# First stage of a two-layer metaformer kernel: GpSimd negates the means and adds epsilon, and VectorE evicts every fourth chunk

## The chip, the cores and the metric

The kernel runs on one core of a Trainium2 chip. The metric is the device time of one execution, in microseconds (us). The kernel before was timed three times: median 3791.55 us, lowest 3790.15, highest 3794.19.

## The reference, cut to what matters

The program computes two layers, each a mixer and a feed-forward part, on an image batch x of 32 x 128 channels x 32 x 32. The change touches only the first thing done to x:

```python
def _ln_c(v, eps=1e-6):
    m = jnp.mean(v, axis=1, keepdims=True)      # over the 128 channels of a pixel
    s = jnp.var(v, axis=1, keepdims=True)
    return (v - m) / jnp.sqrt(s + eps)

x = x + _L0_conv_ref(_ln_c(x), ...)             # starts with mean and variance of each
                                                # channel over all pixels (batch norm)
```

So the first stage must give every pixel normalised over its channels, and then the mean and variance of each channel over all 32768 pixels. What follows (a recurrent network over 1024 positions, a mixture of experts, a row-wise convolution, a second recurrence) is not touched.

## The kernel before, in words

Each engine runs its own list of instructions in the order in which they are written; semaphores join them. The first stage cuts x into 64 chunks of 512 pixels (`CHUNKS`), channels on the partitions, and passes every chunk t through these steps; u = t % 4 names the buffer:

1. SyncE loads the chunk (256 KB) into `XS[:, u]`, four chunks ahead.
2. TensorE, `tokens` (L820): four 128x128 transposes into `bank[u]`, so that pixels lie on the partitions.
3. VectorE, `over_channels`: four `bn_stats` (L595), then for chunk t-6 the statistics over pixels (`over_tokens`, one `bn_stats`, L610), then four `bn_aggr` (L601) that give mean and variance in `MVX`, then `MX0 = -mean` (L604) and `VX = var + eps` (L605).
4. GpSimd, `deviations`: `RX = VX ** -0.5` (L385), `NX = MX0 * RX` (L387).
5. ScalarE, `normed` (L496): four ACTIVATEs, x * RX + NX, into `XT[:, u]`.
6. TensorE, `channels` (L829): four transposes back, into `bank[4 + u]`.
7. ScalarE, `evict` (L502): one copy of 128x512 from PSUM into the resident array X.

`skewed` writes the order on TensorE (tokens of chunk t, then channels of chunk t-4) and on ScalarE (normed of chunk t, then evict of chunk t-3). There are four buffers of each kind: tokens of chunk t+4 waits until chunk t has been normed.

The loops are unrolled by four chunks. VectorE runs chunks 0 to 7 in straight code, then a loop over 8 to 31, one addition of biases (L620), a loop over 32 to 63, and the last six `over_tokens`. GpSimd has three loops: chunks 0 to 31, chunks 32 to 55, 56 to 63. In the middle one each chunk also carries a piece of the convolution weights that GpSimd splits into a high and a low part (L392 `CWH`, L394 `CWL`). After the last `over_tokens` the semaphore `norm_done` stands at 64, and TensorE (L838) and the batch norm go on from there.

`wait_first` is a wait followed by an increment of a counter that no one waits for.

Of the kernel before, what the change touches and what calls it, by code (L numbers as in the profile page):

```python
# [8 lines left out]
ALU = mybir.AluOpType  # L9
# [13 lines left out]
EPS_C, EPS_T, EPS_BN = 1e-6, 1e-5, 1e-5  # L23
# [23 lines left out]
def metaformer(nc, x, w_inT, b_in, w_ihT, b_ih, w_hhT, b_hh, w_outT, b_out, gamma0, beta0,  # L47
# [8 lines left out]
    with ctx:  # L56
        def sb(name, shape, dt=F32):
            return ctx.enter_context(nc.sbuf_tensor(name, shape, dt))

        def sem(name):  # L60
            return ctx.enter_context(nc.semaphore(name))
# [28 lines left out]
        MVX = sb("MVX", [128, 4, 4, 2])  # L90
        VX, MX0, RX, NX = (sb(n, [128, 4, 4]) for n in ("VX", "MX0", "RX", "NX"))
# [40 lines left out]
        bank = [ctx.enter_context(nc.psum_tensor(f"bank{i}", [128, 512], F32)) for i in range(8)]  # L132
# [14 lines left out]
        XF = X[:, :, :].rearrange("p b l -> p (b l)")  # L147
# [12 lines left out]
             "zb_ps", "sh0_ready", "zb_ready", "ys_zero"))  # L160
        eb_zero, quad_ready = sem("eb_zero"), sem("quad_ready")
        bias_ready, pre_open = sem("bias_ready"), sem("pre_open")
        bias_in, cwh_ready = sem("bias_in"), sem("cwh_ready")
        (xin_ready, z_ps, th_ready, inp_ready, pre_ready, tanh_done, h_sb, o_ps, tc_ready, t1_ps, moe_ps,
         mv1_ready, r1_ready, mx_ready, e_ready, g_ready, gq_ready, gt_sb, acc_ps, acc_sb, comb_done, mv2_ready,
         r2_ready, xlt_ready, t23_ps, xl_sb, cc_ready, conv_ps, y_ready, t3c_ready, t4_ps, mv3_ready, r3_ready,
# [12 lines left out]
        stx, mv_own = sem("stx"), sem("mv_own")  # L179
# [27 lines left out]
        sp_waits, pool_waits, dve_waits = sem("sp_waits"), sem("pool_waits"), sem("dve_waits")  # L207

        def wait_first(eng, s, value, count):

            eng.wait_ge(s, value)
            eng.sem_inc(count, 1)
# [29 lines left out]
        CHUNKS = B * L // 512  # L242
# [104 lines left out]
        def _(pool):  # L347
# [33 lines left out]
            def deviations(k, split_from=None):  # L381
                for u in range(4):
                    t = k * 4 + u
                    pool.wait_ge(mvx_ready, t + 1)
                    nc.gpsimd.tensor_tensor(RX[:, u, :], VX[:, u, :], NHALF[:, :], ALU.pow).then_inc(px1, 1)  # L385
                    pool.wait_ge(px1, t + 1)
                    nc.gpsimd.tensor_tensor(NX[:, u, :], MX0[:, u, :], RX[:, u, :], ALU.mult).then_inc(rx_ready, 1)  # L387
                    if split_from is not None:
                        piece = t - 4 * split_from
                        cols = bass.ds(piece * CW_PIECE, CW_PIECE)  # L390
                        raw = XF[:, bass.ds(B * L - TAPS * C + piece * CW_PIECE, CW_PIECE)]
                        nc.gpsimd.tensor_copy(CWH[:, cols], raw).then_inc(cwh_ready, 1)  # L392
                        wait_first(pool, cwh_ready, piece + 1, pool_waits)
                        nc.gpsimd.tensor_tensor(CWL[:, cols], raw, CWH[:, cols], ALU.subtract)  # L394

            with pool.Fori(0, CHUNKS // 8) as k:
                deviations(k)
            pool.wait_ge(w_ld, W_LD)
            with pool.Fori(CHUNKS // 8, CHUNKS // 8 + 6) as k:
                deviations(k, split_from=CHUNKS // 8)  # L400
            with pool.Fori(CHUNKS // 8 + 6, CHUNKS // 4) as k:
                deviations(k)
# [87 lines left out]
        def _(act):  # L490
# [7 lines left out]
                last.then_inc(xt_ready, 1)  # L498

            def evict(t, u):  # L500
                act.wait_ge(tout_ps, t + 1)
                nc.scalar.copy(XF[:, bass.ds((t & (CHUNKS - 1)) * 512, 512)], bank[4 + u][:, :]).then_inc(x_ready, 1)  # L502

            skewed(act, normed, evict, 3)
            act.wait_ge(bias_in, 1)
            act.wait_ge(pre_open, 1)
# [76 lines left out]
        def _(dve):  # L583
# [8 lines left out]
            def over_channels(t, u):  # L592
                dve.wait_ge(tin_ps, t + 1)
                for j in range(4):
                    last = nc.vector.bn_stats(STX[:, u % 2, j, :], bank[u][:, j * 128:(j + 1) * 128])  # L595
                last.then_inc(stx, 1)
                if not isinstance(t, int) or t >= 6:
                    over_tokens(t - 6)
                wait_first(dve, stx, t + 1, dve_waits)
                for j in range(4):  # L600
                    last = nc.vector.bn_aggr(MVX[:, u, j, :], STX[:, u % 2, j, :])  # L601
                last.then_inc(mv_own, 1)
                dve.wait_ge(mv_own, t + 1)
                nc.vector.tensor_scalar(MX0[:, u, :], MVX[:, u, :, 0], -1.0, None, ALU.mult)  # L604
                nc.vector.tensor_scalar(VX[:, u, :], MVX[:, u, :, 1], EPS_C, None, ALU.add).then_inc(mvx_ready, 1)  # L605

            def over_tokens(t):
                at = t & (CHUNKS - 1)
                dve.wait_ge(x_ready, t + 1)
                nc.vector.bn_stats(STAT0[:, bass.ds(at, 1), :].rearrange("p t s -> p (t s)"),  # L610
                                   XF[:, bass.ds(at * 512, 512)]).then_inc(norm_done, 1)

            for t in range(8):
                over_channels(t, t % 4)
            with dve.Fori(2, CHUNKS // 8) as k:
                for u in range(4):
                    over_channels(k * 4 + u, u)
# [3 lines left out]
            with dve.Fori(CHUNKS // 8, CHUNKS // 4) as k:  # L621
                for u in range(4):
                    over_channels(k * 4 + u, u)
            for t in range(CHUNKS - 6, CHUNKS):
                over_tokens(t)

            dve.wait_ge(norm_done, 64)
            nc.vector.bn_aggr(MV0[:, :], STAT0[:, :, :].rearrange("p t s -> p (t s)")).then_inc(mv0_ready, 1)
# [175 lines left out]
        def _(pe):  # L804
# [19 lines left out]
            def channels(t, u):  # L824
                pe.wait_ge(xt_ready, t + 1)
                if not isinstance(t, int) or t >= 4:
                    pe.wait_ge(x_ready, t - 3)
                for j in range(4):
                    last = nc.tensor.transpose(bank[4 + u][:, j * 128:(j + 1) * 128], XT[:, u, j * 128:(j + 1) * 128],  # L829
                                               IDN)  # L830
                last.then_inc(tout_ps, 1)

            skewed(pe, tokens, channels, 4)
            pe.wait_ge(norm_done, 64)
            pe.wait_ge(w_ld, W_LD)
# [8 lines left out]
            for t in range(2):  # L844
                last = mm(bPRE[t][:, 0:128], none, none, start=True, stop=True)  # L845
# [3 lines left out]
            for k in range(KI):  # L849
                last = mm(bank[7][:, k:k + 1], WIN[:, k * 128:(k + 1) * 128], SH0[:, 0:1], start=True, stop=True)  # L850
# [240 lines left out]
```

## Time and profile before

| | us |
|---|---|
| median of three runs | 3791.55 |
| profiled execution, its own time | 3791.35 |
| its span | 3789.3 |
| TensorE busy | 3617.0 |
| VectorE busy | 2458.5 |
| ScalarE busy | 1460.8 |
| GpSimd busy | 1362.4 |

The profiled execution's own time is its span and 2.05 us around it. The busy times are over the whole span; how the first stage is bound can't be read from them. That stage takes the first 139.5 us. The page cuts the span into 40 slices of 94.7 us and gives busy tenths: in the first two, VectorE has 8 and 7, ScalarE 8 and 6, TensorE 6 and 7, GpSimd 6 and 4.

### The profile page before, as it was taken

How to read it: one execution, taken by the hardware profiler on the slowest of the kernel's cores; microseconds unless marked ns; L12 is line 12 of the kernel's file. 1: busy time of each engine (PE TensorE's matmuls, PEld its weight loads, DVE VectorE, ACT ScalarE, POOL GpSimd, SP SyncE). 2: the span in 40 equal slices, each digit the busy share in tenths (PEclk: the TensorE clock that was granted, in tenths of full speed). 3: DMA queues.
4: the chain of work that ended last, by engine and by line, in shares of the span. 5: the costliest groups of instructions: out<-in, count | busy, mean ns of one | idle time of the engine just before them, and what ended most of it. 6: DMA issues, size and time to landing. Idle time of an engine off the chain costs nothing.

```text
span 3789.3 us, 224561 instructions
## 1 busy us (share of the span) xinstructions
PE 3617.0 (95%) x88978; PEld 3037.5 (80%) x88978; DVE 2458.5 (65%) x10716; ACT 1460.8 (39%) x5317; POOL 1362.4 (36%) x3151
## 2 busy tenths in 40 slices
PE   6789999999999999999999999999999999988987
PEld 5678888888888888888888888888888885444444
DVE  8777777777777777777777777777777772111111
ACT  8633333333333333333333333333333332333332
POOL 6424444444444444444444444444444441000000
PEclk8899999999999999999999999999999999999999
DMA  5200000000000000000000000000000001121112
GB/s 172 54 8 12 11 12 11 11 11 11 11 12 11 11 11 11 12 11 11 11 11 11 12 11 11 11 11 11 12 11 11 11 8 37 53 75 53 53 51 61
DMA packets 219010, 90.06 MB, mean 24 GB/s; under 512 B 139952, under 2 KB 205904, under 8 KB 218704
## 3 DMA queue, kind: packets, MB, share of 16 engines
q1 hardware_dynamic: 218832, 87.28, 8.9%
q8 instruction: 161, 2.64, 0.3%
q14 instruction: 17, 0.14, 0.0%
HBM read 53.70 MB, written 33.55 MB: 23 GB/s over the span
## 4 chain that ended last, share of the span: by engine, by line
PE 52%; DVE 14%; issue 13%; POOL 12%; ACT 5%; POOLq 2%; DVEq 1%; ACTq 1%; DMA 0%; SPq 0%
PE bank L877 13%; PE bank L954 6%; PE bank L865 6%; PE bank L1034 6%; PE bank L947 5%; PE bank L1018 5%; PE bank L898 3%; ACT Y L574 3%; POOL CI L423 2%; DVE ACC L688 2%; POOL R L472 2%; POOL R L453 2%; PE bank L1042 2%; PE bank L922 1%; PE bank L931 1%
## 5 line engine op out<-in xcount | busy, mean ns | idle before, releaser
L877 PE MATMUL bank<-WHH,H 128*32 128x128 f32 x32768 | 1097.9, 275 | 34.4 <-DVE H L656 34.3
L877 PEld LDWEIGHTS bank<-WHH,H 128*32 128x32 f32 x32768 | 857.0, 110 | 137.2 <-DVE H L656 88.1
L865 PE MATMUL bank<-WIH,INP 128*32 128x128 f32 x16384 | 635.8, 273 | 1.5 <-DVE INP L705 1.5
L688 DVE SCALAR_TENSOR_TENSOR ACC<-bank,GR,ACC 128x128 f32<-128x128 f32 x1792 | 512.8, 332 | 0.8 <-ACT ACC L528 0.3
L865 PEld LDWEIGHTS bank<-WIH,INP 128*32 128x32 f32 x16384 | 468.9, 110 | 1.9 <-DVE INP L705 1.8
L1034 PEld LDWEIGHTS bank<-Y,VT 128*32 128x32 f32 x8192 | 162.3, 108 | 318.5 <-ACT Y L574 309.3
L545 ACT ACTIVATE EX<-MX 128x1 f32<-128x1 f32 x256 | 75.4, 295 | 832.7 <-DVE MX L737 832.7
L521 ACT ACTIVATE HTOK<-bank 128x128 f32<-128x128 f32 x1024 | 279.4, 273 | 260.6 <-PE bank L877 258.9
L787 DVE TENSOR_SCALAR bank<-INP,SH 128x512 f32<-128x512 f32 x66 | 49.6, 753 | 505.8 <-ACT Y L574 505.8
L574 ACT ACTIVATE Y<-bank 128x32 f32<-128x32 f32 x1024 | 202.6, 198 | 416.9 <-PE bank L1034 416.9
L1042 PE MATMUL bank<-INP 128*32 128x512 bf16 (+1 forms) x4096 | 350.4, 344 | 3.0 <-issue 3.0
L954 PE MATMUL bank<-CCH,CWL 128*128 128x256 f32 x1152 | 349.6, 304 | 2.2 <-DVE LTOK L700 2.2
L954 PE MATMUL bank<-CCH,CWH 128*128 128x256 f32 x1152 | 349.8, 304 | 1.5 <-DVE LTOK L700 1.5
L656 DVE STREAM_TRANSPOSE H<-HTOK 128x128 f32<-128x128 f32 x1024 | 313.7, 306 | 56.9 <-ACT HTOK L521 40.4
L954 PE MATMUL bank<-CCL,CWH 128*128 128x256 f32 x1152 | 338.7, 294 | 0.0
L1034 PE MATMUL bank<-Y,VT 128*32 128x32 f32 x8192 | 276.4, 207 | 57.2 <-issue 4.5
L465 POOL TENSOR_SCALAR V<-MV 128x1 f32<-128x1 f32 x256 | 57.0, 223 | 757.5 <-DVE MV L722 757.5
L510 ACT COPY bank<-BG 128x128 f32<-128x128 f32 x1026 | 276.4, 269 | 38.2 <-PE bank L845 5.8
L898 PE MATMUL bank<-H,WOUT 128*32 128x128 f32 x8192 | 270.6, 273 | 0.8 <-ACT LC L561 0.8
L1018 PE MATMUL bank<-XR,ACC 128*32 128x64 f32 x4032 | 266.7, 354 | 3.1 <-issue 3.1
L451 POOL TENSOR_SCALAR V<-MV 128x1 f32<-128x1 f32 x256 | 57.4, 224 | 488.3 <-DVE MV L667 488.2
L947 PE MATMUL bank<-EWH,TCH 128*128 128x512 f32 x512 | 229.0, 447 | 0.0
(157 smaller groups left out, 7184.4 us busy)
## 6 DMA issues: line engine op xcount, KB each, us to landing
CI<-in_x SPq DMA_DIRECT2D x64, 256.0 KB, 2.6
XR<-in_x SPq DMA_DIRECT2D x32, 512.0 KB, 4.7
lt_rows<-LC SPq DMA_DIRECT2D x256, 64.0 KB, 1.6
XR<-lt_rows SPq DMA_DIRECT2D x32, 512.0 KB, 4.0
out<-X SPq DMA_DIRECT2D x8, 2048.0 KB, 10.0
WHH<-in_w_hhT SPq DMA_DIRECT2D x1, 1024.0 KB
X<-in_conv_w SPq DMA_DIRECT2D x1, 576.0 KB
WIH<-in_w_ihT SPq DMA_DIRECT2D x1, 512.0 KB
```

What stands on the lines that cost most here:

```text
L521: nc.scalar.activation(HTOK[:, :], bPRE[t % 2][:, 0:128], ACT.Tanh).then_inc(tanh_done, 1)
L574: nc.scalar.activation(YS[:, w, :], bank[w // 16][:, (w % 16) * B:(w % 16 + 1) * B], ACT.Sigmoid).then_inc(y2, 1)
L656: nc.vector.transpose(H[:, 1 - s, :, t, :], HTOK[:, :].rearrange("p (k i) -> p k i", k=KH)).then_inc(h_sb, 1)
L688: ins = nc.vector.scalar_tensor_tensor(acc[:, :], src, GR[:, e:e + 1], acc[:, :], ALU.mult, ALU.add)
L865: mm(pre[B * j:B * j + B, 0:128].rearrange("p (k i) -> p k i", k=KH), INP[:, par, k, t * B:(t + 1) * B], of_group(WIH[:, k, :], j), start= ...
L877: last = mm(bPRE[t % 2][B * j:B * j + B, 0:128].rearrange("p (k i) -> p k i", k=KH), H[:, ph, k, pt, :], of_group(WHH[:, k, :], j), start= ...
L898: last = mm(bM[m, 0:TOK], WOUT[:, k, m], H[:, s, k, :, :].rearrange("p s b -> p (s b)"), start=(k == 0), stop=(k == KH - 1), skip_group_ch ...
L947: return mm(EPS_BANKS[h][:, :], tok[:, :], w4[:, 512 * h:512 * h + 512], start=(k == 0), stop=(k == 2))
L954: last = mm(bC[:, 0:2 * TOK].rearrange("p (b w) -> p b w", w=WW), w4[:, at * C:(at + 1) * C], tok[:, half, :, at:at + WW], start=(k == 0), ...
L1018: last = mm(bank[h][m, at:at + PIECE * B].rearrange("p (w b) -> p w b", b=B), FWST[:, m], src, start=False, stop=True, skip_group_check=True)
L1034: last = mm(bank[w // 16][m, (w % 16) * B:(w % 16 + 1) * B], VT[:, m], YS[:, (w - 1) % WW, :], start=False, stop=True, skip_group_check=True)
L1042: mm(bank[6][m, 0:WARM if piece is None else WARM_PIECE], ZERO[:, m], ZERO[:, 0:WARM if piece is None else WARM_PIECE], start=True, stop=True)
```

## The change

Three edits, all in the first stage:

- VectorE no longer computes `MX0` and `VX`. GpSimd does, as two `tensor_scalar` instructions ahead of its power, with a wait on a semaphore of its own (`pvx`) between them and the power. `mvx_ready` is now raised by the last `bn_aggr`, and the wait of VectorE on its own `mv_own` is gone.
- ScalarE no longer evicts the chunks with t % 4 = 3; it only raises `x_ready` in their place. VectorE evicts them (`evict_fourth`), after the `bn_aggr` of chunk t+3, that of chunk 63 after the loops and before the last six `over_tokens`.
- `over_tokens` and `channels` wait for such a chunk on a new semaphore, `xp_ready`.

```diff
@@ def deviations(k, split_from=None): (GpSimd)
-                    pool.wait_ge(mvx_ready, t + 1)
+                    wait_first(pool, mvx_ready, t + 1, pool_waits)
+                    nc.gpsimd.tensor_scalar(MX0[:, u, :], MVX[:, u, :, 0], -1.0, None, ALU.mult)
+                    nc.gpsimd.tensor_scalar(VX[:, u, :], MVX[:, u, :, 1], EPS_C, None, ALU.add).then_inc(pvx, 1)
+                    pool.wait_ge(pvx, t + 1)
                     nc.gpsimd.tensor_tensor(RX[:, u, :], VX[:, u, :], NHALF[:, :], ALU.pow).then_inc(px1, 1)
@@ def evict(t, u): (ScalarE)
+                if u == 3:
+                    act.wait_ge(x_ready, t)
+                    act.sem_inc(x_ready, 1)
+                    return
@@ def over_channels(t, u): (VectorE)
                 if not isinstance(t, int) or t >= 6:
-                    over_tokens(t - 6)
+                    over_tokens(t - 6, (u + 2) % 4)
                 wait_first(dve, stx, t + 1, dve_waits)
                 for j in range(4):
                     last = nc.vector.bn_aggr(MVX[:, u, j, :], STX[:, u % 2, j, :])
-                last.then_inc(mv_own, 1)
-                dve.wait_ge(mv_own, t + 1)
-                nc.vector.tensor_scalar(MX0[:, u, :], MVX[:, u, :, 0], -1.0, None, ALU.mult)
-                nc.vector.tensor_scalar(VX[:, u, :], MVX[:, u, :, 1], EPS_C, None, ALU.add).then_inc(mvx_ready, 1)
+                last.then_inc(mvx_ready, 1)
+                if u == 2 and not (isinstance(t, int) and t < 6):
+                    evict_fourth(t - 3)
+
+            def evict_fourth(t):
+                dve.wait_ge(tout_ps, t + 1)
+                nc.vector.tensor_copy(XF[:, bass.ds((t & (CHUNKS - 1)) * 512, 512)], bank[7][:, :]).then_inc(xp_ready, 4)
 
-            def over_tokens(t):
+            def over_tokens(t, u):
                 at = t & (CHUNKS - 1)
-                dve.wait_ge(x_ready, t + 1)
+                if u == 3:
+                    dve.wait_ge(xp_ready, t + 1)
+                else:
+                    dve.wait_ge(x_ready, t + 1)
...
+            evict_fourth(CHUNKS - 1)
             for t in range(CHUNKS - 6, CHUNKS):
-                over_tokens(t)
+                over_tokens(t, t & 3)
@@ def channels(t, u): (TensorE)
                 if not isinstance(t, int) or t >= 4:
-                    pe.wait_ge(x_ready, t - 3)
+                    if u == 3:
+                        pe.wait_ge(xp_ready, t - 3)
+                    else:
+                        pe.wait_ge(x_ready, t - 3)
```

GpSimd's list in the loop over chunks 32 to 55, one chunk of it, the kernel before first (`HTOK`, `H`, `XR` and other names in such lists and rows are the memory that a tile shares: `XT` lies in `XR`, `XS` in `CI`, the statistics over pixels in `H`):

```order
L384 REGISTER_ALU
L385 TENSOR_TENSOR RX<-VX,NHALF 128x4 [waits mvx_ready]
L387 TENSOR_TENSOR NX<-MX,RX 128x4 [waits px1]
L392 ISA
L392 COPY CWH<-X 128x48
L211 REGISTER_ALU
L394 REGISTER_ALU [waits cwh_ready]
L394 TENSOR_TENSOR CWL<-X,CWH 128x48
```

And with the change:

```order
L211 REGISTER_ALU
L385 TENSOR_SCALAR MX<-MVX 128x4 [waits mvx_ready]
L386 TENSOR_SCALAR VX<-MVX 128x4
L388 TENSOR_TENSOR RX<-VX,NHALF 128x4 [waits pvx]
L390 TENSOR_TENSOR NX<-MX,RX 128x4 [waits px1]
L395 ISA
L395 COPY CWH<-X 128x48
L211 REGISTER_ALU
L397 REGISTER_ALU [waits cwh_ready]
L397 TENSOR_TENSOR CWL<-X,CWH 128x48
```

Two instructions stand ahead of each power, and the power now has a wait of its own ahead of it; the rest of the chunk is as it was.

VectorE's list in the loop over chunks 8 to 31, the chunk with u = 2, before:

```order
L595 BN_STATS STX<-bank 128x6 [waits tin_ps]
L595 BN_STATS STX<-bank 128x6 x3
L609 REGISTER_ALU
L610 REGISTER_ALU [waits x_ready]
L610 ISA
L610 BN_STATS H<-X 128x6
L601 BN_AGGR MVX<-STX 128x2 [waits stx]
L601 BN_AGGR MVX<-STX 128x2 x3
L604 TENSOR_SCALAR MX<-MVX 128x4 [waits mv_own]
L605 TENSOR_SCALAR VX<-MVX 128x4
```

And with the change:

```order
L602 BN_STATS STX<-bank 128x6 [waits tin_ps]
L602 BN_STATS STX<-bank 128x6 x3
L622 REGISTER_ALU
L623 REGISTER_ALU [waits x_ready]
L623 ISA
L623 BN_STATS H<-X 128x6
L608 BN_AGGR MVX<-STX 128x2 [waits stx]
L608 BN_AGGR MVX<-STX 128x2 x3
L615 REGISTER_ALU [waits tout_ps]
L615 REGISTER_ALU
L615 ISA
L615 COPY X<-bank 128x512
```

The pair L604, L605 and its wait are gone from every chunk, and in this one of four the copy from PSUM (L615), with a wait for TensorE (`tout_ps`), stands in their place.

## Rows read from the trace of the kernel before

**Rows 1.** Windows: length, busy and count per engine, PEclk, DMA share, GB/s
```profile
20.00:69.00 49.00, 33.89 (x208) 28.03 (x206) 46.91 (x270) 46.68 (x122) 29.25 (x49) 0.85 0.45 142
69.00:118.00 49.00, 32.90 (x194) 26.09 (x192) 46.57 (x266) 47.02 (x122) 39.16 (x95) 0.83 0.40 129
...
134.00:140.00 6.00, 2.67 (x9) 1.87 (x10) 3.89 (x7) 4.46 (x11) 0.90 (x2) 0.50 0.15 26
```

**Rows 2.** Chain that ended last: start, us, what; one link of first loop
```profile
50.11 0.37 DVE MVX L601 x4
```

**Rows 3.** Timeline, VectorE, first loop: start, us, engine, line, what, idle before
```profile
48.17 0.36 DVE L601 BATCH_NORM_AGGREGATE MVX<-STX 128x2 f32<-128x6 f32 x4
...
48.71 0.88 DVE L595 BATCH_NORM_STATS2 STX<-bank 128x6 f32<-128x128 f32 x4
49.51 0.68 DVE L610 BATCH_NORM_STATS2 H<-X  x1
50.11 0.36 DVE L601 BATCH_NORM_AGGREGATE MVX<-STX 128x2 f32<-128x6 f32 x4
...
52.83 0.89 DVE L595 BATCH_NORM_STATS2 STX<-bank 128x6 f32<-128x128 f32 x4 [0.15 <-issue]
```

**Rows 4.** Timeline, ScalarE, same stretch
```profile
50.21 1.53 ACT L496 ACTIVATE XR<-bank,NX,RX 128x128 f32<-128x128 f32 x4
51.59 0.62 ACT L502 COPY X<-bank 128x512 f32 x1
52.15 1.51 ACT L496 ACTIVATE XR<-bank,NX,RX 128x128 f32<-128x128 f32 x4
```

**Rows 5.** Timeline, GpSimd, first loop
```profile
48.88 1.01 POOL L385 TENSOR_TENSOR RX<-VX,NHALF 128x4 f32<-128x4 f32 x1 [0.65 <-DVE VX L605]
```

**Rows 6.** Timeline, GpSimd, loop that also splits the weights
```profile
78.81 0.31 POOL L394 TENSOR_TENSOR CWL<-X,CWH  x1 [0.25 <-POOL CWH L392]
79.27 1.01 POOL L385 TENSOR_TENSOR RX<-VX,NHALF 128x4 f32<-128x4 f32 x1
...
83.20 1.01 POOL L385 TENSOR_TENSOR RX<-VX,NHALF 128x4 f32<-128x4 f32 x1
84.29 0.20 POOL L387 TENSOR_TENSOR NX<-MX,RX 128x4 f32<-128x4 f32 x1
84.43 0.23 POOL L392 CAST CWH<-X  x1
84.90 0.29 POOL L394 TENSOR_TENSOR CWL<-X,CWH  x1 [0.25 <-POOL CWH L392]
85.15 1.01 POOL L385 TENSOR_TENSOR RX<-VX,NHALF 128x4 f32<-128x4 f32 x1
...
87.36 1.01 POOL L385 TENSOR_TENSOR RX<-VX,NHALF 128x4 f32<-128x4 f32 x1 [0.23 <-DVE VX L605]
```

**Rows 7.** Timeline, GpSimd, chunks 32 and 56
```profile
70.95 1.01 POOL L385 TENSOR_TENSOR RX<-VX,NHALF 128x4 f32<-128x4 f32 x1 [0.89 <-DVE VX L605]
...
119.78 1.01 POOL L385 TENSOR_TENSOR RX<-VX,NHALF 128x4 f32<-128x4 f32 x1 [0.24 <-DVE VX L605]
```

**Rows 8.** Timeline, GpSimd, main loop, the same kind of pair
```profile
173.63 0.22 POOL L470 TENSOR_SCALAR V<-MV 128x1 f32<-128x1 f32 x1
173.94 0.57 POOL L472 TENSOR_TENSOR R<-V,NHALF 128x1 f32<-128x1 f32 x1
```

**Rows 9.** Source L640: a VectorE copy from PSUM, min/median/max
```profile
L640 DVE CAST EWH<-bank x1: 682/682/682, 144.6 to 144.6; 128x512 fp32r<-128x512 f32 x1
```

**Rows 10.** Timeline, all engines, end of the stage
```profile
135.01 1.51 ACT L496 ACTIVATE XR<-bank,NX,RX 128x128 f32<-128x128 f32 x4
...
136.57 1.11 PE L829 MATMUL bank<-IDRW,XR 128*128 128x128 f32 x4 [0.82 <-ACT XR L496]
137.03 2.47 DVE L610 BATCH_NORM_STATS2 H<-X 128x6 f32<-128x512 f32 x4 [1.24 <-ACT X L502]
```

**Rows 11.** Source L387: GpSimd durations, min/median/max
```profile
L387 POOL TENSOR_TENSOR NX<-MX,RX x64: 200/201/203, 7.8 to 134.8; 128x4 f32<-128x4 f32 x64
```

More of the change, by code:

```diff
@@ L162, in metaformer @@
         bias_ready, pre_open = sem("bias_ready"), sem("pre_open")
-        bias_in, cwh_ready = sem("bias_in"), sem("cwh_ready")
+        bias_in, cwh_ready, pvx, xp_ready = (sem(n) for n in ("bias_in", "cwh_ready", "pvx", "xp_ready"))
         (xin_ready, z_ps, th_ready, inp_ready, pre_ready, tanh_done, h_sb, o_ps, tc_ready, t1_ps, moe_ps,
```

## The prediction

> **What bounds the kernel now.** I read the stage in four steps. First the windows over the stage [rows 1]: VectorE and ScalarE are both busy for about 95% of 20 to 118 us (46.9 and 46.7 us of 49), TensorE is not (33.9), and GpSimd goes from 29.3 of 49 in the loop over chunks 8 to 31 to 39.2 of 49 in the loop that also splits the convolution weights, chunks 32 to 55. Then the chain that ended last, to decide between the two busy ones: chunk after chunk it runs through VectorE's bn_aggr [rows 2]. Then VectorE's timeline [rows 3]: a chunk comes every 1.94 us (48.17 to 50.11) with no gap but at the end of the loop body (0.15 us of "issue"; the next bn_stats starts 0.24 us later than elsewhere). So VectorE sets the pace, about 8.0 us for four chunks.
>
> Then the two engines that would be next. ScalarE [rows 4]: four ACTIVATEs take 1.38 us to the start of the copy, the copy 0.56 to the next ACTIVATE, 1.94 in all: it is at the limit too, and only a change that relieves both can speed this stage. GpSimd in the first loop waits 0.65 us in each chunk for VectorE [rows 5]. But in the split loop a chunk costs GpSimd 1.95 us from power to power without any wait (83.20 to 85.15), and the wait is down to 0.23 us once in four chunks (87.36) [rows 6]. At the loop's end the next power starts 0.46 us after the start of the subtraction (78.81 to 79.27), in place of 0.25 (84.90 to 85.15), so four chunks cost it 4 x 1.95 + 0.21 = 8.01 us. From the power of chunk 32 to that of chunk 56 it was 119.78 - 70.95 = 48.83 us [rows 7], 8.14 for four. GpSimd has 0.13 us of room in four chunks there, and the change gives it two instructions more in each.
>
> **The change, part by part.** The stage has three stretches and an end; I sum them against the profiled execution's own time, 3791.35 us (span 3789.3 and 2.05 around it), 0.20 under the median.
>
> *Chunks 0 to 7.* Loads and filling bind here, I count nothing.
>
> *Chunks 8 to 31 (six loop bodies), VectorE.* Removed: between the start of bn_aggr and the next bn_stats lie 0.54 us (48.17 to 48.71). bn_aggr itself is busy 0.36, and on this engine an instruction that waits for nothing starts about 0.08 before the end of the one ahead (49.51 + 0.68 against 50.11) [rows 3], so 0.28 would be left: up to 0.26 saved a chunk, 1.04 in four. Some of it goes to register work that the pair covered; I take 0.23, 0.92 in four. Added: one copy of 128x512 from PSUM. The nearest row is a copy with a cast of that size and source, 0.682 us [rows 9]; less the overlap of 0.08 it is 0.60 a body. Net -0.32 a body, -1.9 for six; bounds -0.44 and 0.
>
> The copy's wait: it needs the transposes back of chunk 4k-1, and comes after bn_aggr of chunk 4k+2. From the start of bn_aggr of a chunk: power at +0.71 (48.17 to 48.88) [rows 3, 5], so by the pair's price below at +0.9; +1.1 to NX (83.20 to 84.29) and 0.2 more; ACTIVATEs 1.5; then eight transposes of TensorE, about 1.1, or 2.2 at half clock (1.11 for four at clock 0.50 [rows 10]). Together 4.8 to 5.9. VectorE arrives three chunks and a loop end later, 3 x 1.71 + 0.24 + 0.3 = 5.7. So it mostly doesn't wait. Behind this wait stand the statistics of the next chunk, for which GpSimd waits; I put 0.4 us on it for the six bodies. Stretch: -1.5, between -2.6 and +1. ScalarE isn't in the way: 4 x 1.38 + 3 x 0.56 = 7.2 us a body [rows 4]. GpSimd starts earlier by nearly 0.3 us, at the end of bn_aggr instead of after the pair: -0.3 once.
>
> *Chunks 32 to 55, GpSimd.* Each chunk gains MX0, VX and the wait on `pvx`. The trace has no such pair on 128x4 but the same kind on 128x1: an addition of 0.22 us whose result the power awaits, 0.31 from start to start (173.63 to 173.94) [rows 8]. MX0 ahead of it waits for nothing: 0.22 less 0.05 of overlap, 0.17. Together x = 0.48 us a chunk. From below: successive independent instructions can start 0.14 apart (84.29 to 84.43) [rows 6], and a dependent one 0.27: x = 0.40. From above, with the counter's increment not hidden, 0.56. Nothing hides it: the engine has 0.13 us of room in four chunks. The four buffers don't help either, since the engine that binds is not waiting. Six bodies of 8.01 + 4 x 0.48 = 9.93 are 59.6 us in place of 48.8: +10.8; bounds +8.8 (x = 0.40) and +12.7 (x = 0.56). All that VectorE and ScalarE save in this stretch is lost in waiting for GpSimd.
>
> *Chunks 56 to 63.* GpSimd without the split needs 1.24 + 0.48 = 1.72 a chunk. VectorE is ahead by now, and ScalarE limits: from the first ACTIVATE of chunk 56 to that of 63 seven times 1.38 and five copies of 0.56, 12.5 us, plus 1.8 from MX0(56): 14.3. Before, it was 135.01 - 119.78 = 15.2 [rows 7, 10]. -1.0; bounds -1.2 and 0.
>
> *The end.* Before: ACTIVATEs of chunk 63 at 135.01, four transposes of 1.11 from 136.57, ScalarE's copies alongside, and the last four bn_stats of 137.03 end at 139.50: 4.5 us [rows 10]. Now the copy of chunk 63 stands ahead of all six over_tokens on VectorE: 1.56 + 1.11 + 0.07, copy 0.60, six bn_stats 5 x 0.60 + 0.68 = 3.7 (from 2.47 for four): 7.0. +2.5. At full clock the transposes would take half: +2.0. After that TensorE goes on with the same list.
>
> Sum: -1.5 - 0.3 + 10.8 - 1.0 + 2.5 = +10.5 us, 3791.35 to 3801.85; from the median, 3802.0. The ends of the terms give +6.7 to +15.9.
>
> The moved pair and the port: GpSimd's NX took 200 to 203 ns in all 64 chunks, whatever VectorE did beside it [rows 11], so nothing here shows GpSimd blocked by VectorE's pair. The Trainium skill (SBUF — State Buffer, Who interferes with whom) lets a VectorE instruction in a two-port mode, which tensor_scalar on SBUF can enter, hold the ports shared with GpSimd until it is done. By it GpSimd would win time back when the pair leaves VectorE; the copy from PSUM, with one SBUF side, would not block it. That gives the third rival.
>
> **The rivals.**
> - *GpSimd's pair is cheap.* If both instructions overlap as NX and the cast do, x = 2 x 0.14 = 0.28, the six bodies are 6 x (8.01 + 1.12) = 54.8, +5.9, and with -0.3 for all other terms together the sum is +5.6, 3797.2. The point at which it decides is x = 0.36 (six bodies +7.9): under it the kernel is not slower by what can be measured. For: successive GpSimd rows do overlap. Against: the power must await VX, and the like pair shows 0.31 for that alone [rows 8]. 0.12.
> - *The ring closes on VectorE's copy.* If VectorE waits for TensorE in most bodies, as it would at half clock, nothing is gained before chunk 32: about 3804.5. Against: 5.7 against 4.8 at full clock, and PEclk is 0.85 on average [rows 1]. 0.12.
> - *The port is given back.* If in each chunk of the split loop the pair had blocked GpSimd for the 0.26 us that it costs VectorE, 24 x 0.26 = 6.2 us come back: +4.3, 3795.9, within what can't be told from no change. Against: [rows 11]. 0.03.
> - *The relief works throughout* (faster than before): GpSimd isn't the limit because it runs its new pair in gaps that the trace shows as busy. Then 14 bodies at -0.44, +2.5 at the end and -0.3: -4.0, 3787.5, and this decides only if x is under 0.04, the room that a chunk has. Against: 1.95 us of work in a chunk of 2.03. 0.05.
>
> **How the numbers follow.** The forecast has 0.68. A measurement of this kernel can tell about 0.2%, 7.6 us, from no change, so slower begins at 3799.1. Slower: nearly all of the second rival and 0.93 of the forecast, 0.75. Same: the first and third, most of the last, and the forecast's lower end, 0.23. Faster by over 0.2%: 0.02. The range 3796.5 to 3807 takes in the bounds of x (3800.0 and 3803.9), the first two rivals and about 2 us for the rest.
>
> **What would show it.** Right: in the split loop no idle time of GpSimd ahead of MX0, about 2.43 us from power to power, and VectorE idle in each body behind TensorE; power 32 to power 56 near 60 us; before chunk 32 bodies of 7.6 to 7.8 us on VectorE; seven us from the last ACTIVATEs to norm_done; beyond it the same durations as before. Wrong: power to power under 2.3 us in the split loop, a GpSimd row of the new pair far from 0.22 us, or VectorE idle ahead of its copies before chunk 32.

## The result, and the profile after

Slower, as forecast, but by twice as much as forecast. In six runs of each the changed kernel took 3815.79 us (median; 3811.75 to 3817.82) and the kernel before 3794.24 (3790.15 to 3797.48): a ratio of 1.0056, 95% interval 1.0044 to 1.0067. Forecast were 3802.0 us, +10.5, and a range from 3796.5 to 3807. The profiled execution has a span of 3811.8 us against 3789.3.

The stage tells nearly all of it. It ended at 139.53 us before (the start of the first instruction behind the last statistics over pixels, VectorE's `bn_aggr` into `MV`) and ends at 158.31, 18.8 us later. The stage's stretches, from powers and ACTIVATEs of the same chunks in both traces (us):

| stretch | before | after | difference | forecast |
|---|---|---|---|---|
| start to the power of chunk 8 | 22.93 | 23.33 | +0.4 | 0 |
| to the power of chunk 32 | 48.02 | 47.69 | -0.3 | -1.8 |
| to the power of chunk 56 | 48.83 | 65.12 | +16.3 | +10.8 |
| to the first ACTIVATE of chunk 63 | 15.23 | 15.10 | -0.1 | -1.0 |
| to the stage's end | 4.52 | 7.07 | +2.5 | +2.5 |

In the rows below PE is TensorE, PEld its loading of weights, DVE VectorE, ACT ScalarE and POOL GpSimd; L388 is line 388 of that run's kernel.

The windows over the stage (length, then busy time and count of PE, PEld, DVE, ACT and POOL, then granted clock, DMA share, GB/s) answer to [rows 1]:

```profile
20.00:69.00 49.00, 31.56 (x200) 25.57 (x199) 45.84 (x233) 44.60 (x118) 41.69 (x100) 0.89 0.45 141
69.00:118.00 49.00, 33.72 (x150) 26.78 (x149) 35.49 (x174) 34.50 (x89) 38.77 (x107) 0.57 0.31 103
```

In the first loop GpSimd has gone from 29.3 us busy of 49 to 41.7, and VectorE is still at 45.8. In the second stretch VectorE and ScalarE fall from 46.6 and 47.0 to 35.5 and 34.5, and GpSimd doesn't rise (39.2 before, 38.8 now), though the chain below shows that it sets the pace: busy time is not its load, since the gaps between its short instructions aren't counted.

The chain of waits for the first loop, which ran through VectorE's bn_aggr in [rows 2], now runs through GpSimd's instructions of every chunk (start, us, what):

```profile
48.50 0.24 POOL MX L385
48.80 0.24 POOL VX L386
49.11 1.04 POOL RX L388
```

The timeline of GpSimd there shows a chunk of 1.93 us without any idle time that another engine ended, where [rows 5] had a wait of 0.65:

```profile
47.18 1.04 POOL L388 TENSOR_TENSOR RX<-VX,NHALF 128x4 f32<-128x4 f32 x1
48.30 0.20 POOL L390 TENSOR_TENSOR NX<-MX,RX 128x4 f32<-128x4 f32 x1
48.50 0.24 POOL L385 TENSOR_SCALAR MX<-MVX 128x4 f32<-128x4 f32 x1
48.80 0.23 POOL L386 TENSOR_SCALAR VX<-MVX 128x4 f32<-128x4 f32 x1
49.11 1.04 POOL L388 TENSOR_TENSOR RX<-VX,NHALF 128x4 f32<-128x4 f32 x1
```

From start to start: NX to MX0 0.20, MX0 to VX 0.31, VX to the power 0.31, the power to NX 1.12 (it was 1.09). Against 1.24 for power and NX alone the price of the pair, x in the prediction, is 0.69 us a chunk, and with 0.24 us at the end of the loop body 7.96 us for four chunks: VectorE's pace before, by accident. So in this loop next to nothing is gained.

The split loop, the answer to [rows 6]:

```profile
98.35 1.04 POOL L388 TENSOR_TENSOR RX<-VX,NHALF 128x4 f32<-128x4 f32 x1
99.47 0.20 POOL L390 TENSOR_TENSOR NX<-MX,RX 128x4 f32<-128x4 f32 x1
99.61 0.22 POOL L395 CAST CWH<-X  x1
100.08 0.28 POOL L397 TENSOR_TENSOR CWL<-X,CWH  x1 [0.25 <-POOL CWH L395]
100.33 0.25 POOL L385 TENSOR_SCALAR MX<-MVX 128x4 f32<-128x4 f32 x1
100.64 0.23 POOL L386 TENSOR_SCALAR VX<-MVX 128x4 f32<-128x4 f32 x1
100.95 1.04 POOL L388 TENSOR_TENSOR RX<-VX,NHALF 128x4 f32<-128x4 f32 x1
```

2.60 us from power to power in place of 1.95, x = 0.65: MX0 to VX 0.31, VX to the power 0.31, and 0.03 for the longer power; MX0 starts 0.25 behind the subtraction, as the power did before. The powers of chunks 32 and 56, the answer to [rows 7]:

```profile
71.02 1.04 POOL L388 TENSOR_TENSOR RX<-VX,NHALF 128x4 f32<-128x4 f32 x1
...
136.14 1.04 POOL L388 TENSOR_TENSOR RX<-VX,NHALF 128x4 f32<-128x4 f32 x1
```

65.1 us in place of 48.8. The end of the stage, the answer to [rows 10] (all engines):

```profile
151.24 1.50 ACT L499 ACTIVATE XR<-bank,NX,RX 128x128 f32<-128x128 f32 x4 [0.43 <-POOL NX L390]
...
152.80 1.11 PE L846 MATMUL bank<-IDRW,XR 128*128 128x128 f32 x4 [0.82 <-ACT XR L499]
154.02 0.69 DVE L615 COPY X<-bank 128x512 f32<-128x512 f32 x1 [5.29 <-PE bank L846]
...
154.63 3.65 DVE L623 BATCH_NORM_STATS2 H<-X 128x6 f32<-128x512 f32 x6
158.31 1.89 DVE L642 BATCH_NORM_AGGREGATE MV<-H 128x2 f32<-128x384 f32 x1
```

The copy stands ahead of all six bn_stats, which end 7.07 us after the first ACTIVATE of chunk 63.

### The profile page after: what moved, and what is told of

It reads as the page before. It is cut to its first block, busy times and chain, and to the rows that moved or that the text cites. A ratio compares the mean times of both kernels' runs of the same rounds, so it can differ in the third digit from the quotient of the medians.

```text
span 3811.8 us, 224657 instructions
## 1 busy us (share of the span) xinstructions
PE 3642.2 (96%) x88978; PEld 3044.2 (80%) x88978; DVE 2447.6 (64%) x10604; ACT 1453.1 (38%) x5301; POOL 1390.3 (36%) x3279
## 4 chain that ended last, share of the span: by engine, by line
PE 60%; DVE 16%; issue 11%; POOL 6%; ACT 3%; DVEq 2%; POOLq 0%; DMA 0%; SPq 0%; ACTq 0%
PE bank L894 16%; PE bank L882 7%; DVE ACC L702 6%; PE bank L915 6%; PE bank L971 6%; PE bank L1051 6%; PE bank L964 5%; PE bank L1035 5%; ACT Y L581 3%; POOL R L475 2%; DVE H L670 2%; PE bank L1059 2%; PE bank L939 1%; PE bank L948 1%; POOL RX L388 1%
## 5 line engine op out<-in xcount | busy, mean ns | idle before, releaser
L894 PE MATMUL bank<-WHH,H 128*32 128x128 f32 x32768 | 1101.7, 275 | 24.3 <-DVE H L670 13.2
L688 DVE SCALAR_TENSOR_TENSOR TC<-bank,BOUT,XR 128x128 f32<-128x128 f32 x256 | 115.9, 453 | 180.2 <-PE bank L915 118.2
```

The source lines that it names most:

```text
L894: last = mm(bPRE[t % 2][B * j:B * j + B, 0:128].rearrange("p (k i) -> p k i", k=KH), H[:, ph, k, pt, :], of_group(WHH[:, k, :], j), start= ...
```

## The experiments

All are built from one of the two kernels. The ratios are to the kernel before, run on the same chip; a median of one experiment is compared with that of another by these ratios.

**The pair alone.**

```diff
# from the kernel before: deviations and over_channels as in the change,
# evict, over_tokens and channels as before
```

> The pair moved to GpSimd, the eviction of every fourth chunk left on ScalarE. Theory 1 (GpSimd's own price of the pair, 0.65 us a chunk by the profile after, makes it the engine that binds in the whole stage): GpSimd 1.93 us a chunk before chunk 32 and 2.60 in the split loop as in the changed kernel, first power of chunk 32 to that of 56 about 65 us, no gain before chunk 32, end as before: +16 us on the kernel before. Theory 2 (the loss beyond the forecast comes from the ring through VectorE's in-order copy and its wait for a slow TensorE): without that copy the split loop falls back to my 9.93 us a body and the kernel is +11 us or less.

Measured: 3807.95 us against 3792.04, ratio 1.0039 (1.0025 to 1.0054). The powers of chunks 32 and 56 in its trace:

```profile
72.02 1.04 POOL L388 TENSOR_TENSOR RX<-VX,NHALF 128x4 f32<-128x4 f32 x1
...
137.12 1.04 POOL L388 TENSOR_TENSOR RX<-VX,NHALF 128x4 f32<-128x4 f32 x1
```

65.10 us, where the whole change has 65.12; before chunk 32 it is 47.70 against 47.69. VectorE's copy has no part in the loss of either loop. Theory 1 holds. The kernel is about 14 us slower in its span, 16 by the medians as expected, and the stage's end comes at 156.74.

**The eviction alone.**

```diff
# from the changed kernel: deviations and the end of over_channels as before
```

> The eviction of every fourth chunk moved to VectorE, the pair left on VectorE. Theory 1 (VectorE binds, the copy costs its 0.6 us a body, and it never waits long for TensorE): bodies of 8.6 us in place of 8.0 and 8.1, 14 of them +8, the end +2.5: +10 to +11 us. Theory 2 (the copy's wait for TensorE closes the ring): bodies over 9 us with idle time ahead of the copy, +15 us or more.

Measured: 3804.65 us against 3792.04, ratio 1.0031 (1.0018 to 1.0043). The body is 8.74 us before chunk 32 and 8.85 behind it. VectorE's timeline around a copy:

```profile
45.50 0.17 DVE L609 TENSOR_SCALAR VX<-MVX 128x4 f32<-128x4 f32 x1
45.71 0.69 DVE L615 COPY X<-bank 128x512 f32 x1
46.31 0.88 DVE L599 BATCH_NORM_STATS2 STX<-bank 128x6 f32<-128x128 f32 x4
```

The copy takes 0.60 us from its start to that of the next bn_stats, as taken, and starts 0.21 after VX where a bn_stats started 0.07 after it: 0.74 us a body, and no wait for TensorE in the loops. Theory 1 holds, with 12 to 13 us in place of 10 to 11, since a body is 8.74 and not 8.6. Each half of the change is slower alone: the stage ends 17.2 us later with the pair, 14.3 with the eviction, 18.8 with both. The copy lies in VectorE's idle time once GpSimd sets the pace.

**Without the split of the weights.** The middle loop leaves out the two instructions that split a piece, and the parts are set to zero; so the convolution is left out of the result, and the other instructions stay.

```diff
-                    if split_from is not None:
+                    if False:
...
+            nc.gpsimd.memset(CWH[:, :].bitcast(F32), 0.0)
+            nc.gpsimd.memset(CWL[:, :].bitcast(F32), 0.0)
             pool.wait_ge(mv0_ready, 1)
```

> The changed kernel without the split of the convolution weights in the middle loop (their high and low parts are set to zero after the loops, so the convolution is left out of the result; the instructions of the rest are the same). Theory 1: GpSimd needs 1.93 us a chunk throughout, 8.0 a body, the pace that VectorE had before; against the same kernel before the change without the split only the end is longer: +2 to +3 us. Theory 2 (VectorE's copy and the clock): +8 us or more remains.

> The kernel before the change, also without the split. VectorE binds it: bodies of 8.0 us in place of 8.14 in the middle, about 1 us faster than before by both theories. It is the base for the run with the change and without the split.

Measured: the changed kernel without the split 3796.72 us, ratio 1.0010 (1.0001 to 1.0020); the kernel before without the split 3792.49, 1.0001 (0.9991 to 1.0011). From the power of chunk 32 to that of 56 they take 49.3 and 48.7 us: of the 16.3 us in that stretch 0.6 are left. The window of the changed kernel over it:

```profile
69.00:118.00 49.00, 33.33 (x192) 27.02 (x192) 44.27 (x219) 44.01 (x115) 40.79 (x97) 0.83 0.37 129
```

VectorE and ScalarE are back at 44.3 and 44.0 us of 49, and the granted clock at 0.83. The loss of that stretch needs both: two more instructions on GpSimd, and chunks in which it had no room. I had expected 2 to 3 us between the two kernels; the medians are 4.2 apart and the stages' ends, 143.70 and 138.42, 5.3: the end of the stage has 2.5 of it, the stretch above 0.6, and the first chunks, up to the power of chunk 8, 2.4 (24.27 and 21.91). Nor did the kernel before gain the 1 us that I expected: it needs 48.7 us there without the split too, 8.1 a body, so that this was VectorE's own pace in its second loop, not 8.0.

**VX ahead of MX0**, so that MX0 covers the power's wait:

```diff
-                    nc.gpsimd.tensor_scalar(MX0[:, u, :], MVX[:, u, :, 0], -1.0, None, ALU.mult)
                     nc.gpsimd.tensor_scalar(VX[:, u, :], MVX[:, u, :, 1], EPS_C, None, ALU.add).then_inc(pvx, 1)
+                    nc.gpsimd.tensor_scalar(MX0[:, u, :], MVX[:, u, :, 0], -1.0, None, ALU.mult)
```

> The changed kernel with VX computed ahead of MX0 on GpSimd, so that MX0 stands between VX and the power that waits for it. Theory 1 (a start-to-start price of 0.31 us is paid behind every tensor_scalar of this engine, wait or no wait): a chunk stays at 1.93 us before chunk 32 and 2.60 in the split loop, the time stays at +21 to +22 us. Theory 2 (MX0 is cheap where it is, 0.17 us as I took it, and the power's wait for VX makes the rest): with the wait covered a chunk falls by 0.07 to 0.14 us and the kernel by 2 to 5 us.

Measured: 3810.22 us against 3795.90, ratio 1.0040 (1.0026 to 1.0054). GpSimd in the first loop:

```profile
48.52 0.23 POOL L385 TENSOR_SCALAR VX<-MVX 128x4 f32<-128x4 f32 x1
48.84 0.23 POOL L386 TENSOR_SCALAR MX<-MVX 128x4 f32<-128x4 f32 x1
49.03 1.04 POOL L388 TENSOR_TENSOR RX<-VX,NHALF 128x4 f32<-128x4 f32 x1
50.15 0.20 POOL L390 TENSOR_TENSOR NX<-MX,RX 128x4 f32<-128x4 f32 x1
50.43 0.23 POOL L385 TENSOR_SCALAR VX<-MVX 128x4 f32<-128x4 f32 x1
```

The power now starts 0.19 after the instruction ahead of it instead of 0.31, but that one starts 0.31 after VX, which it doesn't wait for, and VX 0.28 after NX. A chunk is 1.91 us in place of 1.93 and 2.59 in place of 2.60 in the split loop. So the second tensor_scalar starts 0.31 behind the first in either order, where I had taken 0.17. Covering the wait for VX brings the power forward by 0.12, but VX itself starts 0.08 to 0.11 later behind the instruction ahead of it than MX0 did: theory 2's gain of 0.07 to 0.14 a chunk isn't there. In both loops together this order takes 1.8 us less than the changed kernel's, and the stage ends at 156.74, 17.2 us later than before. The time, +14 us, is less than the +21 to +22 that I expected by theory 1; the 1.8 us are all that the loops show of it, and the intervals of this ratio and of the changed kernel's (1.0044 to 1.0067) overlap.

**Both as tensor_tensor**, against constants in a tile that is free in this stage:

```diff
-                    nc.gpsimd.tensor_scalar(MX0[:, u, :], MVX[:, u, :, 0], -1.0, None, ALU.mult)
-                    nc.gpsimd.tensor_scalar(VX[:, u, :], MVX[:, u, :, 1], EPS_C, None, ALU.add).then_inc(pvx, 1)
+                    nc.gpsimd.tensor_tensor(MX0[:, u, :], MVX[:, u, :, 0], GA[:, 0:4], ALU.mult)
+                    nc.gpsimd.tensor_tensor(VX[:, u, :], MVX[:, u, :, 1], GA[:, 4:8], ALU.add).then_inc(pvx, 1)
```

> The changed kernel with the pair on GpSimd as two tensor_tensor instructions against constant tiles (mean times -1, variance plus epsilon), both the form of NX, which took 0.20 us and let the next one start 0.14 us after it. Theory 1 (the kind sets the price: tensor_scalar with an immediate holds the engine 0.31, tensor_tensor 0.14 to 0.20): x falls from 0.65 to about 0.45, a chunk to 1.73 before chunk 32 and 2.40 in the split loop, six bodies there about 60 us, the kernel about 6 us faster than the changed one. Theory 2 (any instruction in that place costs 0.31): no difference, 2.60 in the split loop.

Measured: 3804.87 us against 3795.90, ratio 1.0024 (1.0015 to 1.0034). The same place in its trace:

```profile
48.59 0.20 POOL L392 TENSOR_TENSOR NX<-MX,RX 128x4 f32<-128x4 f32 x1
48.78 0.20 POOL L387 TENSOR_TENSOR MX<-MVX,GA 128x4 f32<-128x4 f32 x1
48.93 0.20 POOL L388 TENSOR_TENSOR VX<-MVX,GA 128x4 f32<-128x4 f32 x1
49.21 1.01 POOL L390 TENSOR_TENSOR RX<-VX,NHALF 128x4 f32<-128x4 f32 x1
```

MX0 to VX 0.15, VX to the power 0.28, the power again 1.01 long. A chunk of the split loop is 2.38 us, x = 0.43, and the six bodies there take 58.9 us (65.1 in the change; my forecast for x = 0.48 was 59.6). Before chunk 32 VectorE binds again, with 7.39 us a body, better than the 7.68 that I forecast:

```profile
20.00:69.00 49.00, 29.25 (x208) 23.26 (x208) 48.29 (x247) 45.91 (x121) 40.17 (x103) 0.97 0.44 146
```

Its stage ends at 148.29, 8.8 us later than before and 10 earlier than in the change, where I had expected 6 of this edit. That is near the +10.5 of the prediction, and by nearly the terms of its sum: 3.2 us gained up to chunk 32 (forecast 1.8), 10.1 lost in the split loop (10.8), 1.7 lost behind it (1.5). This is about the kernel that I had predicted.

**One of each kind**, MX0 as tensor_tensor, VX as tensor_scalar (the edit is shown against the kernel with two tensor_tensor):

```diff
-                    nc.gpsimd.tensor_tensor(VX[:, u, :], MVX[:, u, :, 1], GA[:, 4:8], ALU.add).then_inc(pvx, 1)
+                    nc.gpsimd.tensor_scalar(VX[:, u, :], MVX[:, u, :, 1], EPS_C, None, ALU.add).then_inc(pvx, 1)
```

> The changed kernel with MX0 as a tensor_tensor against a constant tile and VX left as a tensor_scalar. It tells where the 0.16 us lie that tensor_tensor forms saved between MX0 and VX. Theory 1 (two tensor_scalar in a row don't overlap): MX0 to VX 0.15 as with two tensor_tensor, VX to the power 0.31; a chunk of the split loop 2.43 to 2.45 us, the kernel close to the one with both as tensor_tensor. Theory 2 (every tensor_scalar pays for itself, also behind a tensor_tensor): MX0 to VX over 0.2, a chunk of 2.5 us or more.

Measured: 3811.74 us against 3794.64, ratio 1.0047 (1.0032 to 1.0063).

```profile
49.41 0.20 POOL L392 TENSOR_TENSOR NX<-MX,RX 128x4 f32<-128x4 f32 x1
49.59 0.20 POOL L387 TENSOR_TENSOR MX<-MVX,GA 128x4 f32<-128x4 f32 x1
49.86 0.23 POOL L388 TENSOR_SCALAR VX<-MVX 128x4 f32<-128x4 f32 x1
50.17 1.04 POOL L390 TENSOR_TENSOR RX<-VX,NHALF 128x4 f32<-128x4 f32 x1
```

MX0 to VX is 0.27, VX to the power 0.31, and the power is 1.04 long again. A chunk of the split loop is 2.55. Theory 1 of this run (only two tensor_scalar in a row fail to overlap) falls: also behind a tensor_tensor of 0.20 us the tensor_scalar starts 0.07 after its end, where a tensor_tensor starts 0.05 before it. Why, no run here shows.

**MX0 back on VectorE**, VX alone on GpSimd:

```diff
-                last.then_inc(mvx_ready, 1)
+                last.then_inc(mv_own, 1)
+                dve.wait_ge(mv_own, t + 1)
+                nc.vector.tensor_scalar(MX0[:, u, :], MVX[:, u, :, 0], -1.0, None, ALU.mult).then_inc(mvx_ready, 1)
```

> The changed kernel with MX0 left on VectorE and only VX on GpSimd. If the price on GpSimd is paid per instruction (theory 1): x is half, 0.34, 2.28 us a chunk in the split loop, six bodies about 57 us in place of 65 (-8); before chunk 32 GpSimd has room (1.62) and VectorE binds at 8.0 + 0.74 for the copy less 0.3, about 8.4 a body (+3); in all about 5 us faster than the changed kernel, +16 on before. If the price is in the added wait (theory 2): the split loop stays at 2.5 us or more.

Measured: 3812.32 us against 3795.90, ratio 1.0042 (1.0026 to 1.0059), which is the +16 that I expected. The gain of 5 us on the changed kernel isn't in the stage: it ends at 158.00, where the change had 158.31 and, in a second profile, 159.04. The ratios would allow it (1.0042 against 1.0056 and 1.0052), but their intervals overlap. The split loop takes 59.2 us, 5.9 less than in the change and 2 more than expected, with 2.40 to 2.45 us a chunk. Before chunk 32 a body is 8.67 us on VectorE, not 8.4, for the wait on its own bn_aggr stays with MX0 and the copy comes on top: +4.3 on the change. The two nearly cancel.

The split loop of this run also prices the two instructions apart:

```profile
90.46 0.29 POOL L396 TENSOR_TENSOR CWL<-X,CWH  x1 [0.25 <-POOL CWH L394]
90.81 0.23 POOL L385 TENSOR_SCALAR VX<-MVX 128x4 f32<-128x4 f32 x1
91.13 1.04 POOL L387 TENSOR_TENSOR RX<-VX,NHALF 128x4 f32<-128x4 f32 x1
```

VX alone makes a chunk 2.40 us, x = 0.45: it starts 0.35 behind the subtraction, where MX0 starts 0.25 behind it in the change and the power did before, and the power follows 0.31 later. MX0 adds 0.20 to that in the change (2.60). So if the price is taken by leaving an instruction out, MX0 cost 0.20, near the 0.17 of the prediction, and VX 0.45 in place of 0.31. The price isn't half and half, as theory 1 of this run had it.

**The last copy later.**

```diff
-            evict_fourth(CHUNKS - 1)
             for t in range(CHUNKS - 6, CHUNKS):
+                if t == CHUNKS - 1:
+                    evict_fourth(t)
                 over_tokens(t, t & 3)
```

> The changed kernel with VectorE's copy of chunk 63 after the statistics of chunks 58 to 62 instead of ahead of them. By the working of the end: five bn_stats of 0.60 move out of the path, but chunk 62 waits for ScalarE's copy as before; the end is 2.4 to 3 us shorter and nothing else changes. If the end was not on the path, no difference.

Measured: 3813.73 us against 3795.90, ratio 1.0048 (1.0032 to 1.0065). Both loops are as in the change (65.11 us in the split loop). The end, all engines:

```profile
152.24 1.50 ACT L499 ACTIVATE XR<-bank,NX,RX 128x128 f32<-128x128 f32 x4 [0.43 <-POOL NX L390]
...
154.25 1.88 DVE L623 BATCH_NORM_STATS2 H<-X 128x6 f32<-128x512 f32 x3 [2.53 <-ACT X L509]
...
156.04 0.67 DVE L615 COPY X<-bank 128x512 f32<-128x512 f32 x1
```

The stage ends at 157.48, 5.24 us after the first ACTIVATE of chunk 63 in place of 7.07: 1.8 us shorter, not 2.4 or more. The statistics of chunks 60 to 62 now wait for ScalarE's copies, which stand behind its last ACTIVATEs.

**What the experiments point to**: both as tensor_tensor, the last copy later, and the weights split in 4 pieces of 288 columns, one a body, in place of 24 of 48.

```diff
-        CW_PIECE = TAPS * C // 24
+        CW_PIECE = TAPS * C // 4
...
-                    if split_from is not None:
-                        piece = t - 4 * split_from
+                    if split_from is not None and u == 3:
+                        piece = k - split_from
```

> Both forms as tensor_tensor, the copy of chunk 63 after the statistics of chunks 58 to 62, and the weights split in 4 pieces of 288 columns (one a body, chunks 32 to 47) in place of 24 of 48. Theory 1 (GpSimd's load decides): bodies without a piece 7.4 us on VectorE as measured with two tensor_tensor, a piece costs GpSimd about 1.5 us in its body, which so takes 8.3 to 8.5; ten bodies at -0.65 and four at +0.3, the end +0.8: 4 to 5 us faster than before the change. If the ring through VectorE's copy bound (theory 2), 0 or slower.

Measured: 3792.11 us in 11 runs against 3794.64 in 15, ratio 0.9989 (0.9980 to 0.9998): faster by about a thousandth, at the edge of what can be told, and 2.5 us by the medians in place of the 4 to 5 expected. A piece on GpSimd:

```profile
84.31 0.43 POOL L397 CAST CWH<-X  x1
84.98 0.80 POOL L399 TENSOR_TENSOR CWL<-X,CWH  x1 [0.25 <-POOL CWH L397]
85.73 0.20 POOL L387 TENSOR_TENSOR MX<-MVX,GA 128x4 f32<-128x4 f32 x1
```

It costs 1.4 us a body (84.31 to 85.73), where four small ones cost 4 x 0.7. The six bodies before chunk 32 take 44.5 us (48.0 before the change), the stretch from chunk 32 to 56 48.5 (48.8 before the change, 58.9 with two tensor_tensor and 24 pieces), and the stage ends at 137.03, 2.5 us earlier than before. The four bodies with a piece take 8.4 to 8.6 us, the ones without mostly 7.4. Fewer pieces without the rest of the change were not run, so how much of the gain the moved work has isn't shown.

**The two kernels once more**, for the rest of the program behind the stage:

> The changed kernel once more, to see in a second profile whether the 3.7 us by which the rest of the program behind the stage was longer come back. If they belong to the change (theory A): rest of the span again 3653 to 3654 us. If they are from one execution to the next (theory B): anything from 3647 to 3657, as the other runs of this study had; the stage's end again within 1 us of 158.3.

> The kernel before once more, for a second profile of the rest behind the stage (3649.8 us in the first one). Theory A: again 3649 to 3651. Theory B: anything from 3647 to 3657; the stage's end again within 1.5 us of 139.5.

Measured: the change 3814.81 us against 3794.64, ratio 1.0052 (1.0037 to 1.0068), with the stage's end at 159.04 and 3650.9 us of span behind it; the kernel before 3792.59 in its one run, 139.38 and 3651.1. In the first pair of profiles the rest was 3653.5 and 3649.8. So the 3.7 us by which the rest was longer there aren't the change's. In the other kernels the rest runs from 3647.0 to 3656.7. Why it differs by that much isn't known.

## Why the prediction was wrong

- *What bounds the kernel now.* Right: VectorE at 1.94 us a chunk, ScalarE just behind it, GpSimd with 0.13 us of room in four chunks of the split loop. The two runs without the split show that this room is what the change ran into.
- *Chunks 0 to 7.* Put at nothing because loads bind there; the first pair of profiles has +0.4. But the four profiles whose instructions are the change's up to chunk 32 have the power of chunk 8 at 23.3 to 24.3 us, the three of the kernel before, with and without the split, at 21.9 to 22.9. GpSimd's first four powers came 1.59 us apart before and come 1.93 to 1.96 apart now, so its new pace shows there too; the size of the effect is not settled by so few profiles.
- *Chunks 32 to 55, GpSimd.* The mechanism was right, the size was not. The step that failed is the price of the pair, x = 0.48, bounded by 0.40 and 0.56; it was 0.65. The distance from VX to the power was right, 0.31 as in [rows 8]. "MX0 ahead of it waits for nothing: 0.22 less 0.05 of overlap, 0.17" was wrong for the order in which they stand: VX starts 0.31 behind MX0, 0.14 more, and the power row behind a tensor_scalar is longer by the other 0.03. I took the overlap from rows in which a tensor_tensor or a cast followed, and had no row of a tensor_scalar right behind another instruction. The run with VX alone adds that the distance to the power was not the whole price of VX: it also starts 0.35 behind the subtraction, not 0.25. The run with two tensor_tensor has x = 0.43, inside my bounds, so the reading of the stretch stands and the form of the instructions made the difference. Of the missing 5.5 us, 24 x 0.17 = 4.1 are this; about 1.1 is what a body has beside its four chunks, 0.4 us in place of 0.21 (10.80 us a body less 4 x 2.60: 0.27 at its end, 0.13 ahead of its first cast); 0.3 is the first body.
- *Chunks 8 to 31.* Wrong in kind: I let VectorE bind at 7.7 us a body and never summed GpSimd for this loop, where my own numbers gave 4 x 1.72 + 0.21 = 7.1, still under VectorE's. With the real price it is 7.96, and 0.3 of the gain of 1.8 us is left. What I said of VectorE held: bn_aggr to the next bn_stats is 0.28 us, as worked out (timeline of VectorE after):

```profile
100.02 0.36 DVE L608 BATCH_NORM_AGGREGATE MVX<-STX 128x2 f32<-128x6 f32 x4
100.30 0.86 DVE L602 BATCH_NORM_STATS2 STX<-bank 128x6 f32<-128x128 f32 x4
```

  and the copy 0.60.
- *The copy's wait.* It didn't matter in either loop for the time. In the split loop VectorE does sit idle 0.68 us ahead of each copy, but it has that time, as the run of the pair alone shows.
- *Chunks 56 to 63.* -0.1 in place of -1.0: GpSimd at 1.93 us a chunk, not ScalarE, set the pace.
- *The end.* Right, 7.07 us against 7.0.
- *The rivals.* The cheap pair (0.12) was excluded by the chunk of 2.60 us, the ring through VectorE's copy by the run of the pair alone. Of the port given back there is no sign: with VectorE's pair gone NX still took 0.20 us. NX was a weak witness in the prediction, though, since VectorE's pair runs beside it in only 4 of the 64 chunks. The subtraction `CWL` is the better one: in the kernel before, the pair ran beside 23 of its 24 instructions, and its median was 287 ns against 285 without the pair there (the run of the pair alone). One of the 23 took 313 ns, and the VX beside it on VectorE 0.26 us in place of 0.16; that is all. The rule of the Trainium skill (SBUF — State Buffer, Who interferes with whom) that a VectorE tensor_scalar can hold the ports shared with GpSimd can be true without showing here; with the pair gone from VectorE no GpSimd instruction of a chunk got shorter by more than 2 ns in the median. The relief throughout didn't come, but the last kernel shows what it needed: less load on GpSimd than the change leaves.
- *The sum.* The stage missed its +10.5 by 8.3 us: 5.5 in the split loop, 1.5 before it, 0.9 behind it and 0.4 in the first chunks. The stage gives +18.8 us in the first pair of profiles and +19.7 in the second, the medians +21.6 and +20.2. The interval of the first comparison, 1.0044 to 1.0067, is +17 to +25 us, so it holds the stage's share; the last 0.5 to 3 us are not attributed. My range took the bounds of x for the bounds of the cost, and these bounds came from rows of other kinds of instruction.

## What to carry to other kernels

Before work is moved to an engine, sum that engine in every loop in start-to-start times, not busy time: GpSimd was busy 39 us of 49 and full. For small instructions the price is the distance between starts, ahead of the instruction as well as behind it, and here it changed with the form of the instruction and with the one ahead, so take it from a row of the same kind in the same position, and if there is none, bound it from above by duration and gap without overlap. Where the engine that receives the work is also the next to bind, moving work relieves nothing; cut its own overhead first, here by fewer and larger pieces.

## What the runs showed of the hardware that wasn't expected

- On GpSimd a tensor_scalar of 128x4 could cost more than a tensor_tensor of the same size, though its row is only 0.02 to 0.04 us longer (0.225 to 0.244 us against 0.20). VX as a tensor_scalar started 0.31 us behind another tensor_scalar and 0.27 behind a tensor_tensor; as a tensor_tensor it started 0.15 behind one. But MX0 right behind NX started 0.20 after it as a tensor_scalar and 0.18 to 0.19 as a tensor_tensor, so the form alone doesn't set the price. What does, no run here shows. A power behind a tensor_scalar took 1.037 us in place of 1.008.
- TensorE's granted clock was 0.57 on average from 69 to 118 us, against 0.83 before the change, though TensorE was busy for nearly as long (33.7 us against 32.9). In the windows from 80 to 136 us it was 0.50 throughout, which is 1.2 GHz; there TensorE got its chunks 2.7 us apart. It didn't cost time, since GpSimd set the pace without waiting for anyone.
- The split on GpSimd is mostly fixed cost: 0.7 us for 48 columns, 1.4 for 288.
